# Second expert layer: last batch routed in nine steps and sent before all fetches; VectorE's small pieces in attention moved and split

## The diff under test

For f = 1 the 16 routing pieces of batch 3 go into steps 7 to 15, mostly two in a step, in place of steps 7 to 22. GpSimd's order at the end becomes send 2, send 3, fetch 0, fetch 1, fetch 2, fetch 3. The steps at which VectorE adds the results are as they were. In attention, VectorE's small tasks are cut into smaller pieces and put two to four steps later: the eight `max` and the eight `max_index` are split four and four, the marks into two, `late_norm` goes from steps 0 and 1 to steps 4 and 5. GpSimd's `split_out(b + 1, 1)` goes ahead of `early_rows`. No work is added or removed.

```diff
--- before.py
+++ after.py
@@ -67,6 +67,7 @@
 GROUPS = B * NG
 AHEAD = 13
 EARLY = 2
+LAST_ROUTED = {7: (0, 1), 8: (2, 3), 9: (4, 5), 10: (6, 7), 11: (8, 9), 12: (10,), 13: (11, 12), 14: (13, 14), 15: (15,)}
 STEP0, STEP1 = -AHEAD, GROUPS * STEPS
 ACT_BANKS = 3
 LATE_BANKS = 4
@@ -436,9 +437,11 @@
             if f == 0:
                 for k in ((5,), (6,), (7, 8), (9,), (10, 11), (12, 13), (14,), (15,))[s] if 0 <= s < 8 else ():
                     yield 2, k
-            for b, first in ((3, 7 if f else 5),):
-                if 0 <= s - first <= 15:
-                    yield b, s - first
+            if f:
+                for k in LAST_ROUTED.get(s, ()):
+                    yield 3, k
+            elif 0 <= s - 5 <= 15:
+                yield 3, s - 5
 
         @block.sync
         def _(sp):
@@ -910,10 +913,10 @@
                         fetch(0, 3, i)
                 elif G < 4:
                     mix_block(3 * G - 3)
+                if project:
+                    split_out(b + 1, 1)
                 if 1 <= b <= EARLY and g == 2:
                     early_rows(1, b - 1)
-                if project:
-                    split_out(b + 1, 1)
                 if g < 2 and b < B - 1:
                     norm_block(2 * b + 2 + g)
                 if project:
@@ -953,9 +956,8 @@
                 early_sends(2 * (G - 2 * NG) + 1)
 
             send(1, 2)
-            fetch_batch(1, 0)
             send(1, 3)
-            for b in range(1, B):
+            for b in range(B):
                 fetch_batch(1, b)
 
 
@@ -1397,17 +1399,29 @@
                                             mv[:, c, 0:1], rs[:, c:c + 1], ALU.subtract, ALU.mult)
                 ins.then_inc(G_("rows_ready"), 1)
 
+            def largest_of(first, last):
+                for i in range(first, last):
+                    ins = dve.max(m8b[:, i, :], lgb[:, i, :])
+                return ins
+
+            def largest_apart():
+                dve.tensor_tensor(d2[:], m8b[:, :, 1], m8b[:, :, 0], ALU.subtract).then_inc(G_("d2_ready"), 1)
+
             def largest_two():
-                for i in range(TPB):
-                    ins = dve.max(m8b[:, i, :], lgb[:, i, :])
-                link(ins)
-                dve.tensor_tensor(d2[:], m8b[:, :, 1], m8b[:, :, 0], ALU.subtract).then_inc(G_("d2_ready"), 1)
+                link(largest_of(0, TPB))
+                largest_apart()
+
+            def chosen_of(first, last):
+                for i in range(first, last):
+                    ins = dve.max_index(ixb[:, i, :], m8b[:, i, :], lgb[:, i, :])
+                return ins
+
+            def chosen_numbers():
+                return dve.tensor_copy(ixfb[:], ixb[:, :, 0:2])
 
             def chosen_two():
-                for i in range(TPB):
-                    ins = dve.max_index(ixb[:, i, :], m8b[:, i, :], lgb[:, i, :])
-                link(ins)
-                return dve.tensor_copy(ixfb[:], ixb[:, :, 0:2])
+                link(chosen_of(0, TPB))
+                return chosen_numbers()
 
             def batch_top_two(f, b, parts=(0, 1, 2)):
                 if 0 in parts:
@@ -1424,12 +1438,21 @@
 
             def mark_two():
 
+                link(mark_chosen())
+                return marks_ahead()
+
+            def mark_chosen():
+
                 io = iota[:, 0:E].rearrange("p (o e) -> p o e", o=1).broadcast_to([P, TPB, E])
                 for k in range(2):
                     ins = dve.tensor_tensor(hot[:, k], io, ixfb[:, :, k:k + 1].broadcast_to([P, TPB, E]), ALU.is_equal)
                 link(ins)
                 n = TPB * E
-                link(dve.tensor_tensor(marks[:, E:E + n].rearrange("p (t e) -> p t e", e=E), hot[:, 0], hot[:, 1], ALU.add))
+                return dve.tensor_tensor(marks[:, E:E + n].rearrange("p (t e) -> p t e", e=E), hot[:, 0], hot[:, 1], ALU.add)
+
+            def marks_ahead():
+
+                n = TPB * E
                 marked = marks[:].bitcast(F32)
                 link(dve.tensor_tensor(twos[:, 2 * E:], marked[:, E:E + n], marked[:, 0:n], ALU.add))
                 link(dve.tensor_tensor(fours[:, 4 * E:], twos[:, 2 * E:], twos[:, 0:n], ALU.add))
@@ -1694,19 +1717,27 @@
                     if b:
                         dve.wait_ge(G_("rows_early"), 2 * b)
                     scale_piece(b, 3, mv[:, 0:TPB], rs[:, 0:TPB])
-                elif g == 2 and kk == 0:
+                elif g == 2 and kk == 4:
                     scale_piece(b, 4, mv[:, 0:TPB], rs[:, 0:TPB])
                     dve.sem_inc(G_("scale_ready"), 1)
                 elif g == 2 and kk == 15:
                     dve.wait_ge(*max_taken("logits", b))
-                    largest_two()
+                    largest_of(0, TPK)
                 elif g == 3 and kk == 0:
-                    link(chosen_two())
+                    link(largest_of(TPK, TPB))
+                    largest_apart()
                 elif g == 3 and kk == 1:
+                    chosen_of(0, TPK)
+                elif g == 3 and kk == 2:
+                    link(chosen_of(TPK, TPB))
+                    link(chosen_numbers())
+                elif g == 3 and kk == 4:
                     if b:
                         dve.wait_ge(G_("places_early"), b)
-                    mark_two().then_inc(G_("both_early"), 1)
+                    link(mark_chosen())
                 elif g == 3 and kk == 5:
+                    marks_ahead().then_inc(G_("both_early"), 1)
+                elif g == 3 and kk == 7:
                     batch_weights(1, b)
                 elif g == 3 and kk == 9:
                     dve.wait_ge(*max_taken("rank", b))
@@ -1725,8 +1756,8 @@
                     maxima(s, 1)
                 if first in (7, 15) and s < STEP1 - AHEAD:
                     merge_maxima(s, first // 8)
-                if G == NG and kk < 2:
-                    late_norm(kk)
+                if G == NG and kk in (4, 5):
+                    late_norm(kk - 4)
                 if 1 <= b <= EARLY:
                     early_step(b - 1, g, kk)
                 if G == GROUPS - 1:
```

## The program it belongs to

```python
x = x + attn_a(layernorm(x))            # x: (4, 1024, 128); rotation, code book, rms norm
x = x + ffn(layernorm(x))
x = x + attn_b(layernorm(x))            # 16 heads of 8, full softmax over 1024
x = x + ffn(layernorm(x))               # the second expert layer

def ffn(x):                             # 8 experts, hidden 256, two chosen per token
    logits = x @ router_w.T
    top_vals, top_idx = top_k(logits, 2)
    top_w = softmax(top_vals)
    y = square(relu(x @ w1[e])) @ w2[e]         # for the two chosen experts e
    return sum_k top_w[k] * y[top_idx[k]]
```

## Baseline

| | |
|---|---|
| runs before, us | 1171.38, 1177.43, 1177.73 (median 1177.43) |
| profiled execution | 1166.6 us, span 1164.8 us |
| busy: PE / DVE / ACT / POOL | 941.3 / 914.1 / 722.2 / 475.7 us |
| DMA queues q1, q0 (GpSimd's indirect ones) | 71.54 MB, 16.79 MB |
| attention, 280 to 960 us | PE 635.56, DVE 632.79 us busy of 680 |
| one GpSimd issue of a send or fetch | 0.96 / 0.94 us, next one 1.25 us after it |
| GpSimd: send 2 | first issue at 985.11, last at 1008.79 us |
| GpSimd: first issue of fetch 0 | 1026.12 us, 16.37 us idle before it |
| VectorE: first addition of batch 0's results | 1049.77 us |
| last fetch landed, last addition begins | 1156.85 us |

### Its profile

The page is one execution under the profiler, slowest core; times in us unless marked ns, Lnnn a source line. Parts: engine busy times, 40 slices in busy tenths (PEclk is TensorE's granted clock), DMA queues, the critical chain, the costliest instruction groups (busy, mean ns, idle before and its releaser), DMA issues.

```text
span 1164.8 us, 23171 instructions
## 1 busy us (share of the span) xinstructions
PE 941.3 (81%) x8466; PEld 531.2 (46%) x8466; DVE 914.1 (78%) x1938; ACT 722.2 (62%) x1429; POOL 475.7 (41%) x703
## 2 busy tenths in 40 slices
PE   2842886595899999999989999998999999995820
PEld 2432886583343434344333344343443333995810
DVE  6499775367999999999887999888999994674431
ACT  4220343251498989889777889776889889453310
POOL 2026565574545566125501427620401112336563
PEclk9765898695599999999897999897999999998875
DMA  6532334356100222100211200121100001442531
GB/s 228 168 99 65 121 115 123 113 160 221 36 15 5 79 73 76 39 4 3 84 66 40 80 8 9 62 102 44 59 35 9 13 8 58 131 132 76 150 119 54
DMA packets 96497, 89.80 MB, mean 77 GB/s; under 512 B 17021, under 2 KB 79616, under 8 KB 96258
## 3 DMA queue, kind: packets, MB, share of 16 engines
q1 hardware_dynamic: 88194, 71.54, 19.2%
q0 software_dynamic: 8192, 16.79, 4.8%
HBM read 44.98 MB, written 43.25 MB: 76 GB/s over the span
## 4 chain that ended last, share of the span: by engine, by line
PE 42%; DVE 29%; POOL 10%; issue 8%; DMA 6%; ACT 3%; SPq 0%; DVEq 0%; POOLq 0%; ACTq 0%
DVE mxp L1630 19%; PE acc L2123 15%; PE six L2082 9%; POOL hbs L655 4%; PE misc L2082 4%; POOL xs L645 4%; DMA hbs<-yd,dest 3%; PE six L2044 2%; PE six L1915 2%; PE six L2095 2%; ACT PB L1168 1%; DMA xs<-hbs,dest 1%; POOL SC L655 1%; DMA SC<-yd,dest 1%; PE six L1851 1%
## 5 line engine op out<-in xcount | busy, mean ns | idle before, releaser
L1630 DVE TENSOR_REDUCE mxp<-six 128x2 f32<-128x1024 f32 x512 | 591.8, 1216 | 40.5 <-PE six L2095 37.8
L1168 ACT ACTIVATE PB<-six 128x512 f32<-128x512 f32 x688 | 388.2, 598 | 68.1 <-PE six L2082 40.1
L2123 PE MATMUL acc<-PB,Vg 128*32 128x256 f32 x3920 | 324.3, 403 | 13.1 <-ACT SC L1155 13.1
L2095 PE MATMUL six<-K,Q 32*128 32x512 f32 x1024 | 271.6, 529 | 18.3 <-DVE mxp L1630 17.6
L2082 PE MATMUL six<-Q,K 32*128 32x512 f32 x688 | 279.4, 510 | 0.0
L1168 ACT ACTIVATE PB<-misc 128x512 f32<-128x512 f32 x336 | 201.0, 598 | 57.6 <-PE misc L2082 35.7
L2082 PEld LDWEIGHTS six<-Q,K 32*128 32x128 f32 x688 | 112.1, 187 | 152.9 <-ACT PB L1168 86.7
L2082 PE MATMUL misc<-Q,K 32*128 32x512 f32 x336 | 171.8, 511 | 0.0
L645 POOL DMA_INDIRECT xs<-hbs,dest x128 | 126.0, 984 | 92.8 <-DVE dest L1474 32.8
L1065 ACT ACTIVATE PB<-PB 128x512 f32<-128x512 f32 x96 | 58.6, 612 | 133.3 <-DVE PB L1501 133.3
L2123 PEld LDWEIGHTS acc<-PB,Vg 128*32 128x32 f32 x3920 | 79.0, 109 | 134.5 <-issue 84.8
(11 more groups left out here) (325 smaller groups left out, 1024.5 us busy)
## 6 DMA issues: line engine op xcount, KB each, us to landing
yd<-PB SPq DMA_DIRECT2D x40, 256.0 KB, 2.3
kq<-parts SPq DMA_DIRECT2D x16, 512.0 KB, 3.1
K<-kq SPq DMA_DIRECT2D x16, 512.0 KB, 3.8
Q<-kq SPq DMA_DIRECT2D x16, 512.0 KB, 4.5
xs<-turned SPq DMA_DIRECT2D x4, 1472.0 KB, 12.4
K<-xs SPq DMA_DIRECT2D x20, 256.0 KB, 4.6
Q<-xs SPq DMA_DIRECT2D x20, 256.0 KB, 4.6
kq<-parts SPq DMA_DIRECT2D x16, 256.0 KB, 3.2
```

Of the source, the lines that this page charges most:

```text
L1168: act.activation(PB[:, s % 3, j, :], scores, ACT.Exp).then_inc(G_("act_taken"), 1)
L1630: dve.reduce_max(dst, taken_slot("max", s, i).rearrange("p (a n) -> p a n", a=2), AX.X).then_inc(G_("max_taken"), 1)
L2095: ins = pe.matmul(slot[:, c * BLK:(c + 1) * BLK], Q[rows, G % NG, t * P:(t + 1) * P], K[rows, G % NG, th * BLK:(th + 1) * BLK], start=True ...
L2123: ins = pe.matmul(acc[RB * j:RB * (j + 1), n], Vg[:, G % 2, t, j, :], PB[:, s % 3, j, n], start=(t == 0 and half == 0), stop=(t == TPB - 1 ...
```

## Timing with the edit

Change in run time: +0.61%.

The changed kernel took 1180.65 us (median of 42 runs) against 1176.62 us before (42 runs). The ratio is 1.0061, 95% interval [1.0035, 1.0086]: slower by 0.6%, some 7 us. Some executions of either kernel fall in a slower state of the chip; the ratio compares the fast ones alone, while the medians are over all 42 (their quotient is 1.0034). The profiled executions are 1177.4 and 1164.8 us long, 12.6 us apart; the trace is read for where time goes, the ratio for how much.

The account below looks back on a forecast made before the run. GpSimd's issue stream was taken to bound the end of the kernel. A later start of +9 us and -3 us on fetch 0 gave +6 us; with attention's -1 us the sum was +5 us, likeliest 1182.5 us, range 1171 to 1191.

Parts of the forecast that it names:

- Both terms of the sum: Whole kernel: +6 us for the end of the kernel and -1 us for attention, together +5 us.
- GpSimd's stream is the bound: End of the kernel, 1026.12 to about 1157 us: GpSimd never rests longer than its own transfers take.
- TensorE's hole at 1060 to 1080 us: End of the kernel: the change removes this hole beside GpSimd's chain, but no time is to be had there.
- This wait: Step 25: VectorE, and TensorE with it, stands until fetch 0 lands, near 1074 us; fetches behind are still in time.
- the stream starts 9 us later: End of the kernel: the 80 transfers wait for batch 3's routing and begin some 9 us later than before.
- 1032 to 1037 us: Batch 3's routing: its line numbers are known at this time, in place of 1045.3 us.
- fetch 0, while TensorE and SyncE idle, would be 3 us shorter: End of the kernel: fetch 0, 27.5 us before, loses the 3 us by which its transfers were slowed.
- squeezing only brings the line numbers forward: Batch 3's routing: dropping seven steps of relu and weight copies leaves VectorE about 22 us of work; line numbers come sooner.
- Attention, -1 us and at most -4: Attention, both engines some 93% busy: smaller pieces fill VectorE's small idle times, save no work; -1 us, at most -4.
- +6 us for the end: End of the kernel: +9 us for the later stream start, -3 us for the shorter fetch 0.

Follow-up runs that it names:

- the second layer's part alone: Batch 3 routed in steps 7 to 15 and send 3 ahead of fetch 0, attention as before, against the unchanged kernel: ratio 1.0145 [1.0105, 1.0185].

## Afterwards

### Why the prediction was right, and where some of its steps missed

The forecast was 1182.5 us, slower by about 5 us; measured was +0.6%, 7 us. The sign, the bound and the place were right; that it would be slower by over 0.5% had been given a chance of 0.43. Both terms of the sum were too small, and they pull against each other, so part of the closeness is luck.

**The main cause.** The kernel ends with an unbroken stream of GpSimd's indirect transfers: the send of batch 3's rows and the fetches of all four batches, 80 transfers in some 130 us. Putting the send first makes the stream wait for batch 3's line numbers instead of batch 0's results. With the order changed alone, it started 60.4 us after the first transfer of batch 2's send, where it was 41.0 us, and the kernel took 1.62% more [1.28, 1.96]. The order and the squeezed routing together, with attention as before, started it at 51.1 us and cost 1.45% [1.05, 1.85], 17 us of 1169. The whole change is only 0.6% slower. Attention's part, measured alone, gives 0.31% back; that covers some of the difference and not all of it.

**That GpSimd's stream is the bound: right.** Five kernels with different orders, routings and places of the additions have streams of 128.3 to 131.5 us, and after the change GpSimd never waits for a result of TensorE within it. With attention as before, the times follow the stream: a stream that ended 20.4 us later (order alone), 13.3 us (order and routing) and 7.3 us (routing alone) went with +1.62%, +1.45% and +0.65%, some 19, 17 and 8 us.

**That TensorE's hole at 1060 to 1080 us was not worth anything: right.** Before, TensorE stood 17.65 us since batch 3's rows had not been sent. Now it stands some 21 us because VectorE waits 22.52 us in step 25 for the first half of batch 0's fetch. This wait was forecast; its end, at 1075.91 us, near the forecast 1074 us, matches only because attention ended 4.9 us sooner in that execution. With these additions moved twelve steps later, the wait was split into four of 3.5 to 9.2 us, and the last addition still came 185.0 us after send 2 began, exactly as without the move. TensorE is done 15 us before the last fetch begins.

**That the stream starts 9 us later: nearly right at the full clock, too small in the traces of the whole change.** Counted from the same event it starts 10.1 us later with order and routing changed and attention as before, and 14.5 us later in both profiled executions of the whole change. The forecast took seven steps of relu and weight copies off VectorE's 35 us, reached 22 us, and with the waits for TensorE's products put the end of the routing 22 to 27 us after its start. It took 25.5 us with attention as before, so the waits came near the upper end of what was allowed for them: TensorE paused 3.17 us for VectorE's normed rows and 2.69 us for its marks (before, the longest pause in this routing was 1.35 us), and VectorE in turn for TensorE's products. It took 29.9 us in the changed kernel. The further 4.4 us, for which the forecast had no term, are those products run at the low level of TensorE's clock: after the two pauses eight matmuls took some 1.9 us in place of 1.06 us. The forecast also set its line numbers on the clock of the old trace; they came at 1035.3 us, inside its 1032 to 1037 us, only because of the 4.9 us by which attention ended sooner in that execution.

**That fetch 0, while TensorE and SyncE idle, would be 3 us shorter: right for itself, wrong for the sum.** Fetch 0 went from 27.5 to 24.9 us while TensorE and SyncE stood. But send 3, before in TensorE's hole at a DMA share of 0.20, now runs beside batch 2's lines and kept results at a share of 0.51, and went from 24.95 to 27.36 us; fetch 1 went from 27.5 to 30.4 us. The stream is 2.9 us longer, not 3 us shorter. With the order alone changed, send 3 ran at a DMA share of 0.18 and took 25.4 us. The windows of send 3, before and after:

```profile
1053.00:1078.00 25.00, 11.69 (x103) 11.34 (x102) 9.52 (x30) 7.60 (x14) 16.45 (x17) 0.83 0.20 64
```

```profile
1035.00:1062.00 27.00, 22.60 (x203) 22.41 (x202) 12.21 (x34) 11.32 (x22) 14.61 (x16) 1.00 0.51 148
```

The Trainium skill, page "DMA: Bandwidth & Descriptors", section "SWDGE vs HWDGE vs iDMA", says that descriptors of GpSimd's DMAs and of those issued by SyncE feed different queues inside the same DMA engines, and that an engine goes round between them. These rows fit that, though they do not show the turns: pauses for four transfers to land were 1.53 us each in the quiet window and up to 3.80 us in the busy one.

**That squeezing only brings the line numbers forward: incomplete.** Squeezing the routing alone, with the old order, made the kernel 0.65% slower [0.27, 1.04]: VectorE's denser work holds up the experts of batch 0, and the fetch that their results release starts 6.4 us later. In the whole change this path no longer matters, as the send goes first.

**Attention, -1 us and at most -4: the size was low, the bound is open.** Alone it measured -0.31% [-0.59, -0.04], some 3.6 us, with an interval of 0.5 to 6.9 us. The 9 us by which attention is shorter in the two profiled executions are no evidence: kernels with the same attention code took 674.6 to 694.0 us for it. What the smaller pieces did is seen in TensorE's idle time there. It was 32.9 to 36.1 us in five executions without them and 27.4 to 29.9 us in three with them, some 7 us less on average. Most of it is one wait, that of the score products for VectorE's maxima (6.1 to 8.4 us without, 0.6 to 1.4 us with them). VectorE's busy time is hardly less, as forecast (618.5 to 619.6 us, without them 620.7 to 622.9 us); the forecast put too little on the waits that VectorE's long tasks made for TensorE.

So +6 us for the end was really 13 to 17 us, and -1 us for attention about -4 us, perhaps -7. The two misses partly cancel, and the total came out closer than its terms. The terms as measured add up to +6 to +14 us. Against this the whole change measured +0.61%, 7 us [4, 10], and in a second measurement +0.81%, 9 us [5, 14]. What a typical execution of it has, the full clock during the routing or the low one as in both traces, isn't settled.

### What to carry to other kernels

Where an issue stream closes a kernel without a gap, only two things about it count: when its first item can start and how long it is. Moving an item to the front makes all the others wait for that item's inputs, so compare the readiness of the new first item with that of the old one before looking at the holes that the move closes on other engines.
Work squeezed into fewer steps is not priced by the busy time of one engine: each hand-over to another engine and back inside the same step adds its wait, and the steps that are made dense may be those that release something else.

### What the runs showed of the hardware

After the same pause TensorE's clock did not always do the same. In the changed kernel TensorE had waited 3.20 us for VectorE; the windows over the next ten microseconds show a granted clock of 0.57 and 0.75:

```profile
1010.00:1015.00 5.00, 3.34 (x16) 3.34 (x17) 3.93 (x16) 2.09 (x4) 0.00 (x0) 0.57 0.14 41
1015.00:1020.00 5.00, 5.00 (x37) 5.00 (x36) 1.49 (x4) 1.62 (x3) 0.00 (x0) 0.75 0.04 12
```

With the second layer's part alone the pause at the same place was 3.17 us, and the clock stayed at full:

```profile
1031.00:1036.00 5.00, 3.07 (x28) 3.07 (x29) 4.77 (x18) 2.15 (x5) 0.00 (x0) 1.00 0.09 27
1036.00:1041.00 5.00, 5.00 (x48) 5.00 (x47) 2.67 (x16) 2.67 (x5) 0.00 (x0) 1.00 0.27 79
```

At the low level eight expert matmuls took 1.92 us in place of 1.06 us, and the routing took 4.4 us longer (29.9 and 25.5 us). Both executions of the whole change had the drop in full, that with the routing alone had it in part, the two with the second layer's part and attention as before had none. The same five executions all had a second pause there, of 2.69 us: after it eight matmuls took 1.79 to 1.92 us in the first three and 1.06 us in the last two. What decides it isn't known. The Trainium skill, page "TensorE: Matmul & The Clock Gate", section "Part 1: The HAM clock gate", gives this clock two levels, 1.2 and 2.4 GHz. The rows fit that: a window of 5 us in the second execution of the whole change shows 0.50, and 0.57 and 0.75 can be means over windows that hold both.

The attention stretch took 692.6 and 694.0 us at a mean granted clock of 0.93, and 674.6, 681.4 and 682.5 us at 0.96, all in executions of one and the same attention code. So its length went with the clock in the main, and still differed by 8 us at 0.96. A difference of 10 us between two profiled executions says nothing there; the time that TensorE idled, 32.9 to 36.1 us in these five, varied far less than the length.
